# First attention of a four-layer kernel: row maxima by tile halves in one product for both heads, the diagonal raised in the score tiles, products moved between engines

**Trace summary.** The page is one execution under the profiler, slowest core; times in us unless marked ns, Lnnn a source line. Parts: engine busy times, 40 slices in busy tenths (PEclk is TensorE's granted clock), DMA queues, the critical chain, the costliest instruction groups (busy, mean ns, idle before and its releaser), DMA issues. The chain is left out here.

```text
span 2114.9 us, 26299 instructions
## 1 busy us (share of the span) xinstructions
PE 1611.9 (76%) x9065; PEld 1007.2 (48%) x9065; DVE 1163.8 (55%) x2598; ACT 688.4 (33%) x1006; POOL 785.9 (37%) x510
## 2 busy tenths in 40 slices
PE   3899999999899999999966677855219455776547
PEld 2555556565655556656542455634217212222437
DVE  5454555545454455554447523666703659999614
ACT  1333333343134333334305322321002344545112
POOL 0544434554155443455400040001052008898324
PEclk9999999999989999999988975966559767989758
DMA  1000000000000000000000000002320211222052
GB/s 50 6 1 5 5 5 5 5 5 1 6 6 6 0 5 5 5 5 0 1 12 1 6 1 8 24 2 101 88 63 19 56 32 70 78 72 70 17 143 69
DMA packets 47259, 55.97 MB, mean 26 GB/s; under 512 B 8817, under 2 KB 34697, under 8 KB 46913
## 3 DMA queue, kind: packets, MB, share of 16 engines
q1 hardware_dynamic: 44272, 49.00, 7.9%
q0 software_dynamic: 2912, 6.02, 0.8%
HBM read 42.85 MB, written 12.15 MB: 26 GB/s over the span
## 5 line engine op out<-in xcount | busy, mean ns | idle before, releaser
L353 POOL TENSOR_TENSOR l0a_acc<-l0a_E 128x1792 f32<-128x1792 f32 x16 | 64.4, 4023 | 440.3 <-ACT l0a_E L425 440.3
L425 ACT ACTIVATE l0a_E<-l0a_ring 128x1024 f32<-128x1024 f32 x192 | 148.9, 810 | 196.6 <-DVE l0a_scrap L817 196.6
L353 POOL TENSOR_TENSOR l0a_acc<-l0a_acc,l0a_E 128x1536 f32<-128x1536 f32 (+2 forms) x96 | 200.8, 2092 | 9.7
L2543 PE MATMUL mx_ysum<-mx_hst,main_ident 128*128 128x512 f32 x256 | 139.9, 681 | 47.3 <-POOL mx_hst L2631 42.0
L2644 POOL TENSOR_TENSOR mx_dBu<-mx_XI,mx_BB 128x1024 f32<-128x1024 f32 x64 | 137.6, 2177 | 80.4 <-DVE mx_XI L2707 80.4
L812 DVE TENSOR_TENSOR l0a_ring<-l0a_ring,l0a_cap 128x256 f32<-128x256 f32 x128 | 55.4, 433 | 197.4 <-PE l0a_ring L553 197.4
L563 PE MATMUL l0a_agg<-l0a_E,l0a_VH 128*64 128x512 f32 (+3 forms) x768 | 154.1, 508 | 0.2 <-ACT l0a_E L425 0.2
L563 PE MATMUL l0a_agg<-l0a_E,l0a_F 128*64 128x512 f32 (+3 forms) x768 | 141.3, 496 | 0.0
L2616 ACT ACTIVATE mx_dA<-mx_DT,mx_A 128x512 f32<-128x512 f32 x128 | 87.9, 690 | 97.0 <-DVE mx_hst L2724 96.9
L2543 PEld LDWEIGHTS mx_ysum<-mx_hst,main_ident 128*128 128x128 f32 x256 | 52.7, 214 | 117.4 <-POOL mx_hst L2631 60.2
L165 PE MATMUL n_turned<-main_ident,n_xn 128*128 128x128 f32 x96 | 25.8, 457 | 91.3 <-DVE n_xn L135 91.3
(11 more groups left out here) (485 smaller groups left out, 3691.4 us busy)
## 6 DMA issues: line engine op xcount, KB each, us to landing
mx_BB<-mx_brows SPq DMA_DIRECT2D x32, 512.0 KB, 3.7
me_W<-in_f_w SPq DMA_DIRECT2D x16, 256.0 KB
l0a_wp<-in_wqkv SPq DMA_DIRECT2D x16, 192.0 KB
moe_Wg<-in_f_wg SPq DMA_DIRECT2D x8, 256.0 KB
moe_Wu<-in_f_wu SPq DMA_DIRECT2D x8, 256.0 KB
moe_Wd<-in_f_wd SPq DMA_DIRECT2D x8, 256.0 KB
moe_Y<-rt_zeros SPq DMA_DIRECT2D x2, 1024.0 KB, 10.8
e_back<-moe_Y SPq DMA_DIRECT2D x8, 256.0 KB, 5.0
```

Source lines behind the costliest of these rows:

```text
L353: pool.tensor_tensor(dst, src, E[:, :, ecol[jt]:ecol[jt] + w], ALU.add).then_inc(acc_done, 1)
L425: act.activation(E[:, :, at:at + n], pair(k % 2)[:, :, 0:n], ACT.Exp).then_inc(exp_done, 1)
L2543: mm = pe.matmul(ysum[h][:, c * 512:(c + 1) * 512], ident[:, :], hst[:, k % DEEP, c * 512:(c + 1) * 512], start=(n == 0), stop=(n == NS - ...
```

**Old kernel.**

| | value |
|---|---|
| median of 3 runs | 2124.43 us (2123.16 to 2131.59) |
| profiled execution | 2116.9 us, span 2114.9 us |
| TensorE busy over the span | 1611.9 us (76%) |
| VectorE, GpSimd, ScalarE busy | 1163.8, 785.9, 688.4 us |
| mean granted TensorE clock | 0.868 |

**Task.**

```python
q = heads(xn @ Wq) * scale; k = heads(xn @ Wk); v = heads(xn @ Wv)
sim = where(causal_mask, mask_value, einsum('bhid,bhjd->bhij', q, k))
attn = softmax(sim)
out = einsum('bhij,bhjd->bhid', attn, v)
adj = clip(attn + eye(n), 0.0, 1.0)
deg = sum(adj, axis=-1, keepdims=True)
feats = v
for l in range(2):
    h = feats @ gnn_w[l] + gnn_b[l]
    h = einsum('bij,bjd->bid', adj, h) / deg
    feats = gelu(h + feats)
out = out + (feats @ lin_w + lin_b)
return layer_norm(merge_heads(out) @ Wo, gamma_out)
```

**Patch.**

- The maxima of tiles 4 to 7 are joined on VectorE as each is ready and written 64 wide for both heads (`widen_high`); those of tiles 0 to 3 are widened on ScalarE (`widen`). One product a tile, in place of one a tile and head, spreads them, in two groups of four tiles.
- Row sums are formed along the free axis, with 64 columns of ones as weights (`row_sums`), kept by ScalarE, and turned by eight narrow products (`turn_sums`).
- After the first graph layer VectorE adds S - e_ii to the diagonal of the eight score tiles of each head (`set_own`); `add_own` and the features G are gone.
- The attention output is no longer turned. VectorE forms 1/S in the kept layout (`inverse`), in the next unit; GpSimd multiplies and adds it to the mixed features (`quotient`); `turn_u`, `attended` and the four products of `mix` are gone.
- GpSimd also takes the addition of `out2`. ScalarE takes the kept output, the copies U2 and UA and both halves of the maxima, in a new order, and loads the Exp table before the last copies.
- The output projection of a sequence is split: seven of eight products for each tile are issued in `tail`, one in `last`, and the results are read in two copies.

The core of the diff (small context lines left out):

```diff
+            def quotient(n, at):
+                for c in range(2):
+                    pool.wait_ge(inv_done, n * ST - (4 - 4 * c))
+                    pool.wait_ge(ua_kept, n * 2 - (1 - c))
+                    pool.tensor_tensor(half(AT, c), half(AT, c), half(UA, c), ALU.mult).then_inc(at_done, 1)
+                flat = OT[:, :, :].rearrange("p a b -> p (a b)")
+                for c in range(2):
+                    pool.wait_ge(at_done, n * 2 - (1 - c))
+                    pool.wait_ge(gl_kept, n * 2 - (1 - c))
+                    if isinstance(at, int):
+                        dst = OT[:, at - 1, c * 512:(c + 1) * 512]
+                    else:
+                        dst = flat[:, bass.ds(at * SEQ + (c * 512 - SEQ), 512)]
+                    pool.tensor_tensor(dst, half(AT, c), gl(c), ALU.add).then_inc(ot_kept, 1)
+            def out2(g, c):
+                pool.wait_ge(s2a_done, g * 2 + (c + 1))
+                pool.wait_ge(f1b_done, g * 2 + (c + 1))
+                s = heads8(S2, c).rearrange("p a w -> p (a w)")
+                pool.tensor_tensor(s, s, tiles4(F1B, c), ALU.add).then_inc(s2_done, 1)
...
+                    quotient(g, prev)
                 for c in range(2):
                     pool.wait_ge(gelu1_done, g * 2 + (c + 1))
-                    t = slice(4 * c, 4 * c + 4)
-                    pool.tensor_tensor(heads8(G, c), F1[:, t, :].rearrange("p a (h w) -> p (a h) w", w=DH),
-                                       spread(small[:, 2, 8 * c:8 * c + 8], [P, 8, DH]), ALU.mult).then_inc(own_done, 1)
-                for c in range(2):
                     t = slice(4 * c, 4 * c + 4)
                     pool.tensor_tensor(F1B[:, t, :], *add_bias(F1[:, t, :], 1), ALU.add).then_inc(f1b_done, 1)
                 if nb is not None:
                     pool.wait_ge(t1_done, g * 2 + 2)
                     keep_vb(g + 1)
-            for_units(pool, lambda: keep_vb(0), body, lambda n, p: None, lambda b: None)
+                out2(g, 0)
+                out2(g, 1)
...
+            def keep_gl(n, c):
+                act.wait_ge(ot_ready, n * 2 - (1 - c))
+                act.activation(gl(c), prod[:, :], ACT.Identity, bias=linb[:, 0:1]).then_inc(gl_kept, 1)
...
+            def keep_ua(g):
+                wait(act, at_done, g * 2)
                 for c in range(2):
+                    act.activation(half(UA, c), half(UT, c), ACT.Copy).then_inc(ua_kept, 1)
...
+            def keep_sums(g, c):
+                act.wait_ge(r_ready, g * 2 + (c + 1))
+                wait(act, inv_done, g * ST)
+                act.activation(half(RB, c), (prod, turn)[c][:, :], ACT.Copy).then_inc(r_kept, 1)
+            def keep_u2(g, c):
+                act.wait_ge(agg2_ready, g * 2 + (c + 1))
+                act.activation(half(U2, c), agg[c][:, :], ACT.Copy).then_inc(u2_kept, 1)
...
+            def widen(u):
+                act.wait_ge(max_done, u * NMAX + 4)
+                low = mx[:, :, 0:4].rearrange("p h t -> p t h")
+                act.activation(mw[:, 0:4, :, :], spread(low, [P, 4, 2, DH]), ACT.Copy).then_inc(mw_low, 1)
+            def keep_top(u, c):
+                act.wait_ge(mrow_ready, u * 2 + (c + 1))
+                act.activation(half(top, c), turn[:, :], ACT.Copy, scale=-1.0).then_inc(top_kept, 1)
...
+                keep_sums(g, 0)
                 e = eii[:, :, :].rearrange("p a b -> p (a b)")
                 act.activation(e, e, ACT.Exp).then_inc(ediag_done, 1)
                 if nb is not None:
                     keep_hi(ring[0], QH, q_ready, q_hi, SCALE0, g + 1)
                     keep_hi(ring[1], KH, k_ready, k_hi, 1.0, g + 1)
+                keep_sums(g, 1)
                 act.wait_ge(agg1_ready, g * 2 + 2)
                 act.activation(half(UT, 1), agg[1][:, :], ACT.Copy).then_inc(ut_kept, 1)
                 if prev is not None:
                     gelu2(g, 0)
                     gelu2(g, 1)
-                for c in range(2):
-                    act.wait_ge(s1_done, g * 2 + (c + 1))
-                    act.activation(tiles4(F1, c), heads8(S, c).rearrange("p a w -> p (a w)"), ACT.Gelu).then_inc(gelu1_done, 1)
-                    if prev is not None:
-                        keep_ft(g, c)
                 if nb is not None:
-                    keep_v(g + 1)
-                for c in range(2):
-                    if c == 1 and nb is not None:
-                        keep_mrows(g + 1)
-                    act.wait_ge(agg2_ready, g * 2 + (c + 1))
-                    act.activation(half(UT, c), agg[c][:, :], ACT.Copy).then_inc(u2_kept, 1)
+                    keep_v(g + 1, 0)
+                if prev is not None:
+                    keep_ft(g, 0)
+                gelu1(g, 0)
+                if nb is not None:
+                    keep_v(g + 1, 1)
+                if prev is not None:
+                    keep_ft(g, 1)
+                gelu1(g, 1)
+                if prev is not None:
+                    keep_gl(g, 0)
+                keep_u2(g, 0)
+                if prev is not None:
+                    keep_gl(g, 1)
+                if nb is not None:
+                    widen(g + 1)
+                    act.activation(spare[:, :], one[:, 0:1], ACT.Exp)
+                keep_ua(g)
+                if nb is not None:
+                    keep_top(g + 1, 0)
+                keep_u2(g, 1)
+                if nb is not None:
+                    keep_top(g + 1, 1)
...
+            def max_rows(u, *tiles):
+                for it in tiles:
+                    if it == 0:
+                        pe.wait_ge(mw_low, u + 1)
+                    elif it >= 4:
+                        pe.wait_ge(mw_high, u * 4 + (it - 3))
+                        if it == 4:
+                            pe.wait_ge(top_kept, u * 2 + 1)
+                    mm = pe.matmul(turn[:, (it % 4) * P:(it % 4 + 1) * P], mw[:, it, :, :].rearrange("p h w -> p (h w)"),
+                                   identr[:, :], start=True, stop=True)
+                    if it % 4 == 3:
+                        mm.then_inc(mrow_ready, 1)
...
+            def row_sums(g, prev, nb, c):
+                if c:
+                    if nb is not None:
+                        pe.wait_ge(comp_kept, g + 2)
                     else:
+                        pe.wait_ge(ft_kept, g * 2 - 2)
+                elif prev is None:
+                    wait(pe, gl_kept, g * 2)
+                else:
+                    pe.wait_ge(s2a_done, g * 2)
+                pe.wait_ge(acc_done, g * 7 + (7 if c else 3))
+                bank = (prod, turn)[c]
+                if c == 0:
                     for h in range(2):
+                        pe.matmul(bank[hi(h), 0:P], one[:, :], e_tile(h, 0, 0), start=True, stop=True, skip_group_check=True)
+                    for h in range(2):
+                        mm = pe.matmul(bank[hi(h), P:512], one[:, :], acc[:, h, 0:512 - P], start=True, stop=True,
+                                       skip_group_check=True)
                 else:
+                    for h in range(2):
+                        mm = pe.matmul(bank[hi(h), :], one[:, :], acc[:, h, 512 - P:SEQ - P], start=True, stop=True,
+                                       skip_group_check=True)
+                mm.then_inc(r_ready, 1)
...
+            def turn_sums(g):
+                pe.wait_ge(r_kept, g * 2 + 2)
+                for it in range(ST):
+                    mm = pe.matmul(turn[:, 2 * it:2 * it + 2], RB[:, it * P:(it + 1) * P], pick2[:, :], start=True, stop=True)
+                mm.then_inc(s_ready, 1)
...
+                pe.matmul(prod[:, :], lin[:, :], half(FT, c), start=True, stop=True).then_inc(ot_ready, 1)
...
                     for k in range(through[jt], through[jt + 1]):
                         score(g, k)
                     if jt == 4 and nb is not None:
-                        wait(pe, ao_done, g * 2)
                         if prev is None:
                             wait(pe, ft_kept, g * 2)
                         composite(u)
                     attend(g, jt)
                 score(g, 10)
-                row_sums(g, prev, 0, 1, 2)
+                row_sums(g, prev, nb, 0)
...
                 if nb is not None:
...
-                row_sums(g, prev, 3, 4, 5)
                 attend(g, 6)
-                row_sums(g, prev, 6, 7)
                 if nb is not None:
                     pe.wait_ge(exp_done, g * NP + 12)
                     project(ring[1], 1, nb, k_ready)
+                row_sums(g, prev, nb, 1)
                 attend(g, 7)
                 product1(g, 0)
-                if nb is not None:
-                    row_scores(u, 0, 1)
-                product1(g, 1)
-                if nb is not None:
-                    row_scores(u, 2)
-                if prev is not None:
-                    if nb is not None:
-                        pe.wait_ge(comp_kept, u + 1)
-                    turn_f(g, 0)
-                if nb is not None:
```

(165 more changed lines are left out.)

120 lines of the change are left out of this document (47 added, 73 removed).

**Estimate beforehand.** TensorE was taken to bound the first attention until VectorE's ordered list takes over; 4.7 us a unit (75 us) plus some 7 us for the early output projection made 82 us, so 2042 us, range 1998 to 2098.

**Outcome.** The edit saved 4.7% of the run time.

The changed kernel took 2027.2 us (median of 4 runs, 2025.73 to 2028.42) against 2123.8 us before: a ratio of 0.9532, 95% interval 0.9513 to 0.9551, or 96.6 us less. The forecast was 2042 us. The profiled execution took 2026.7 us.

The account below looks back on a forecast made before the run.

Parts of the forecast that it names:

- What leaves TensorE: First attention, each of 16 units: spreading, G and turning products plus a 1.3 us wait go, about 7.7 us, 123 in all.
- Row sums and their turning: TensorE work in each unit of the first attention, taken as even: no gain or loss.
- The reciprocals fit into gaps between the score tiles: VectorE, among the scores: eight new reciprocals a unit, 6.6 us, fit into gaps at up to 1 us of delay.
- first stretch: The 28 us part of a unit where TensorE is busy 27.2 and VectorE 11.9 us; about 2 us saved.
- VectorE's in-order list: Second stretch, row sums to next unit's first score: about 27 us without pause, behind some 4.5 us for the sums.
- second stretch: The 34 us part of a unit where TensorE is busy 31.8 and VectorE 20.7 us; 2.5 to 3 us saved.
- The ends of the two sequences: Output projection issued early, after the longer GpSimd and reciprocal tail: a guess of some 7 us for two sequences.
- The sum: Whole kernel: 4.7 us a unit, 75 us, and some 7 us for the early output projection give 82 us.
- The way to a slower kernel that was named: Diagonals before maxima and reciprocals before scores hold TensorE up over 7.7 us a unit; at 9 us, 2145 us; slower 0.09.

**Why the prediction was right, and which step missed.**

The main cause of the gain is work that left TensorE while TensorE was what the first attention waited for. Before, a unit of 61.6 us had 58.6 us of TensorE work at a granted clock of 1.00; after, one of 56.0 us has 54.1. When the changed kernel was given products on constants in the places of those taken away (about 6.0 us a unit by their start-to-start times, against 5.9 us that the change took away), with the other engines' new work and the program's waits as they were, a unit took 60.6 us and the kernel 2101.2 us instead of 2027.2: 74 of the 97 us came back.

Point by point:

- What leaves TensorE. The forecast summed half of the spreading products, the products with the scaled features, and turning the attention output and turning it back to 6.4 us a unit, and a wait of 1.3 us for the joined maximum. By start-to-start times in the two timelines the products come to 5.9 us, 0.5 less than forecast, and the wait ahead of the spreading products, 1.3 us, is gone, though as much came back elsewhere (below). Row sums and their turning were taken as even: 3.7 us before, 3.5 after. In the main right.
- The reciprocals fit into gaps between the score tiles. Right: with copies in their place the kernel took 2025.5 us and a unit 56.0 us, as with them. They last 0.90 us each at the median and 0.83 us in a run of eight; the forecast had 0.82. The delay of up to 1 us that it allowed for did not show: the first stretch of a unit became 2.1 us shorter, as forecast.
- **The step that missed:** VectorE's in-order list was to take over in the second stretch, 27 us of work without a pause, so that only 2.5 to 3 us would be saved there. 3.5 us were saved. From the row sums to the next unit's first score VectorE has 22.5 us of work in 26.5 us, so the work was put 4.5 us too high, and 4.0 us of pauses were not foreseen. More than that, its list is not the limit: with the diagonals made narrow it had 3.4 us less to do and a unit became only 0.4 us shorter. Most of its list was not what TensorE was waiting for.
- What did give time back is narrower. The row scores use two PSUM buffers of 1024 columns in turn, and each part waits until VectorE has taken the maximum of the buffer's last content, 1.22 us for 1024 columns. The row scores of tiles 6 and 7 now come sooner than these are free: 1.07 us from start to the next group, and 1.83 with the wait ahead, where it was 0.73 and 0.88. With the maxima of tiles 4 to 7 over half of their columns the same kernel took 2001.6 us, 25.6 us less, both groups were back at 0.70 and 0.89 us, and a unit became 1.4 us shorter. So in the changed kernel these releases cost 1.3 to 1.4 us a unit, close to the 1.6 us between the 7.2 us that left TensorE (5.9 of products and 1.3 of waiting) and the 5.6 us gained. It is also the size of the wait for the last maximum that the kernel before had: TensorE's wait for VectorE's maxima has moved more than it has gone. Whether shorter maxima would have gained as much before was not tried.
- The ends of the two sequences. The forecast guessed 7 us for the output projection issued early, less a longer tail through GpSimd. At the end of the first sequence, from the last diagonal reading of the scores to the first statistics of the output, it was 23.6 us before (555.05 to 578.70) and 19.7 after (507.81 to 527.47): 4 us, or 8 if the second sequence gives the same. With the projection late again the kernel took 2044.8 us, 17.6 more: the early issue is worth more than the net. That the longer tail costs the rest is likely, but was not tried alone.
- The sum: 4.7 us a unit and 7 us at the ends were forecast, 5.6 and 8 measured in the places shown, times 16 units. The size is thus 15 us short (82 forecast, 97 measured). The second stretch, 0.5 to 1.0 us a unit short, accounts for 8 to 16 us of that. That these terms add up to the measured 97 is in part luck: in the profiled executions some 8 us of the gain are dips of the granted clock that only the kernel before had in its steady units, which the forecast, at 1.00 throughout, did not have, and the layers behind the first attention took 10.5 us longer after.

The way to a slower kernel that was named, VectorE holding TensorE up by more than what left it, did not come true: what VectorE takes back is about 1.4 us a unit, against 7.2 us that left TensorE.

Left open: the unit with the products put back is still 1.0 us shorter than that of before. The 1.3 us wait for the joined maximum, gone there too, is of that size, but it was not tried alone. Neither was ScalarE's new order. So about three quarters of the gain are shown to be TensorE's work; the last quarter is not divided. In the kernel before, leaving out products worth 3.2 us a unit shortened a unit at full clock by 2.7 us, but the kernel by only 27 us (15 to 34), with more of its units at the lower clock.

**What to carry to other kernels.**

When one engine is busy for 95% of a stretch, price a change by what leaves that engine from start to start, and move work even at a bad rate: here VectorE, GpSimd and ScalarE took 290 us of work more, TensorE 79 less, and the kernel became 97 us shorter. An engine whose list looks full is not yet the limit (nor is a wait gone because it has left its old place); look for what its single results release, since making the maxima shorter gained 25.6 us, and making the diagonals shorter, with nearly as much work less, gained 8. And products that need nothing of the last step belong in the gaps of a tail, even where that tail gets longer by itself.

**What the runs showed of the hardware.**

Widening a maximum on VectorE (two SBUF inputs, 128x128) takes 0.29 us at the median of 64, but up to 1.40 us. The timeline of VectorE, then that of GpSimd in the same stretch of the changed kernel:

```profile
273.47 1.38 DVE L879 TENSOR_TENSOR l0a_mw<-l0a_mx,l0a_mxb 128x128 fp32r<-128x128 f32 x1
...
279.99 0.29 DVE L879 TENSOR_TENSOR l0a_mw<-l0a_mx,l0a_mxb 128x128 fp32r<-128x128 f32 x1
```

```profile
273.42 2.56 POOL L400 TENSOR_TENSOR l0a_F1B<-l0a_F,l0a_gnnb 128x512 f32<-128x512 f32 x2
...
278.45 1.26 POOL L371 TENSOR_TENSOR l0a_S<-l0a_S,l0a_F1B 128x512 f32<-128x512 f32 x1
```

The long one starts just behind a GpSimd addition (the pair that starts at 273.42) and ends 0.15 us after the middle of that pair, where the first of the two ends; the short one starts when GpSimd has ended (279.71). By the Trainium skill, page "SBUF — State Buffer", section "SBUF: two separate sides", VectorE instructions with two SBUF inputs and GpSimd instructions that read SBUF take a shared port pair as an exclusive lock, and "the other fully blocks"; the trace agrees, with 1.38 against 0.29 us. VectorE's addition of T shows the same in the kernel before: of its two runs in one unit the one that began beside a GpSimd addition (at 274.37) took 1.76 us, the other (at 278.11), beside none, 0.68. Work on GpSimd can thus have a price on VectorE that its own duration does not show.

A reciprocal of 128x128 on VectorE takes 0.90 us at the median (0.83 each in a run of eight), against 0.29 us for a two-input operation of that size.

The granted clock of TensorE can dip though the engine is busy for over 95% of a unit: in the profiled execution before, three of eleven steady units had stretches of a few us at 0.50 and were 2.4 to 2.6 us longer than the others; in that after, none had one.
